# An expert FFN with tiles of 384 rows instead of 512

### Which function is being tuned?

```python
# x (16,128,40,40); 8 experts, top 2; D=128, H=512
x = x + conv_block(layernorm_c(x))             # 1x1, 3x3 experts (2 of 4 per image), 1x1, silu
t = tokens(x)                                  # 25600 tokens of 128 channels
xf = layernorm_t(t)
gate_logits = xf @ Wg + bg
top_w, top_i = top_k(gate_logits, 2)
top_w = softmax(top_w)
w_dense = sum(one_hot(top_i, 8) * top_w[..., None], axis=1)
out = 0
for e in range(8):
    h = gelu(xf @ W1[e] + b1[e])               # exact gelu, 128 -> 512
    out = out + w_dense[:, e:e+1] * (h @ W2[e] + b2[e])   # 512 -> 128
t = t + out
```

### What was edited?

TR goes from 512 to 384, so a tile has three blocks of 128 rows (NJ), a phase has 74 tiles instead of 57, and a region of blank rows is 384 rows long. PSUM and the hidden tile keep their banks and use 384 of 512 columns. The number of tiles of an expert can't be got by a shift any more: three small operations on 16 numbers are added to the tables.

```diff
--- before.py
+++ after.py
@@ -31,7 +31,7 @@
 PADW = HW + 2
 XP = 4
 
-TR = 512
+TR = 384
 NJ = TR // 128
 REGION = T + TR
 NT = (T - EF) // TR + EF
@@ -637,7 +637,7 @@
 
 
             pe.wait_ge(end1, 4)
-            psX, psY, psO = psT[:, 0:TR], (psG[:, 0:TR], psT[:, TR:2 * TR]), psK[:, 0:TR]
+            psX, psY, psO = psT[:, 0:TR], (psG[:, 0:TR], psT[:, 512:512 + TR]), psK[:, 0:TR]
 
             def three(o, lh, ll, rh, rl, start, stop):
 
@@ -660,7 +660,7 @@
                     pe.wait_ge(xl_ok, t.n + 1)
                     pe.wait_ge(w_set[t.w], 16 * (t.sets + 1))
                 wait(pe, h_ok, (t.n - 1) * NH + c + 1)
-                three(psM[:, c, :], w_part(t, 0, c), w_part(t, 1, c), xh[:, t.two, :], xl[:, t.two, :], True, True
+                three(psM[:, c, 0:TR], w_part(t, 0, c), w_part(t, 1, c), xh[:, t.two, :], xl[:, t.two, :], True, True
                       ).then_inc(h_mm, 1)
 
             def output(f, t, c):
@@ -818,7 +818,7 @@
                 act.wait_ge(h_mm, t.n * NH + c + 1)
                 if c % 2 == 0:
                     wait(act, hl_ok, (t.n - 1) * 2 + c // 2 + 1)
-                act.activation(h[:, c, :], psM[:, c, :], ACT.Gelu, bias=bias(t, c)).then_inc(h_ok, 1)
+                act.activation(h[:, c, :], psM[:, c, 0:TR], ACT.Gelu, bias=bias(t, c)).then_inc(h_ok, 1)
 
             def high(f, t):
 
@@ -829,7 +829,7 @@
             def y_bias(f, t):
                 act.wait_ge(o_mm, (t.n + 1) * NH)
                 wait(act, yo_mm, t.n)
-                act.activation(yT[:, :], psG[:, 0:TR] if t.two == 0 else psT[:, TR:2 * TR], ACT.Identity,
+                act.activation(yT[:, :], psG[:, 0:TR] if t.two == 0 else psT[:, 512:512 + TR], ACT.Identity,
                                bias=bias(t, NH)).then_inc(yT_ok, 1)
 
             def round_(f, t):
@@ -1125,8 +1125,11 @@
             dve.tensor_copy(padrow[:, :, :], base[:, :, :]).then_inc(pads_ok, 1)
             step(dve.tensor_scalar(tk[:, 0, :, :], rows_of, float(REGION), float(-EF * REGION), ALU.mult, ALU.add))
             step(dve.tensor_tensor(tk[:, 0, :, :], base[:, :, :], tk[:, 0, :, :], ALU.add))
-            step(dve.tensor_scalar(tki[:, :, :], tk[:, 0, :, :], float(TR - 1), None, ALU.add))
-            step(dve.tensor_scalar(tki[:, :, :], tki[:, :, :], TR.bit_length() - 1, None, ALU.logical_shift_right))
+            step(dve.tensor_scalar(tki[:, :, :], tk[:, 0, :, :], 127.0, None, ALU.add))
+            step(dve.tensor_scalar(tki[:, :, :], tki[:, :, :], 7, None, ALU.logical_shift_right))
+            step(dve.tensor_copy(tk[:, 1, :, :], tki[:, :, :]))
+            step(dve.tensor_scalar(tki[:, :, :], tk[:, 1, :, :], float(NJ - 1), float(-(-65536 // NJ)), ALU.add, ALU.mult))
+            step(dve.tensor_scalar(tki[:, :, :], tki[:, :, :], 16, None, ALU.logical_shift_right))
             step(dve.tensor_copy(tk[:, 1, :, :], tki[:, :, :]))
             step(dve.tensor_copy(tk[:, 2, :, :], tk[:, 1, :, :]))
             for e in range(1, EF):
```

### What does the profiler show before the change?

One profiled execution on the slowest core, in us unless ns is written; L12 is line 12 of the kernel. 1 busy time (PEld: TensorE's weight loads), 2 busy tenths in 40 slices (PEclk: granted clock), 3 DMA queues, 4 the chain that ended last, 5 costly groups with the idle time before them and its releaser, 6 DMA issues. The chain is left out here.

```text
span 1441.5 us, 24991 instructions
## 1 busy us (share of the span) xinstructions
PE 1278.0 (89%) x6822; PEld 963.8 (67%) x6822; DVE 1001.6 (69%) x3123; ACT 830.4 (58%) x1536; POOL 758.6 (53%) x873
## 2 busy tenths in 40 slices
PE   4699889999999988717999999999679999999995
PEld 2466656666666655416788888888568888888884
DVE  7557776767766567755677777777547777777774
ACT  4455455555464423305677677777457777777673
POOL 3402546442433344442567667777716666766666
PEclk9799999999999989958999999999889999999998
DMA  8402243322212121167579786758347675656550
GB/s 289 127 12 87 98 150 114 116 81 82 77 42 69 49 80 57 57 221 298 200 235 321 260 293 231 265 169 275 103 172 243 208 257 188 231 180 237 170 189 12
DMA packets 84873, 235.83 MB, mean 164 GB/s; under 512 B 37060, under 2 KB 37332, under 8 KB 76080
## 3 DMA queue, kind: packets, MB, share of 16 engines
q1 hardware_dynamic: 53104, 155.77, 32.6%
q0 software_dynamic: 31680, 79.01, 15.0%
HBM read 202.92 MB, written 89.91 MB: 203 GB/s over the span
## 5 line engine op out<-in xcount | busy, mean ns | idle before, releaser
L821 ACT ACTIVATE h<-psM,wset 128x512 f32<-128x512 f32 x456 | 300.8, 686 | 207.7 <-PE psM L504 207.6
L504 PE MATMUL psM<-xh,wset 128*128 128x512 f32 x912 | 373.1, 410 | 4.0 <-DVE xl L1157 4.0
L1169 DVE TENSOR_TENSOR hl<-h,hh 128x1024 fp32r<-128x1024 f32 x228 | 279.5, 1226 | 118.4 <-ACT hh L827 114.4
L462 POOL DMA_INDIRECT first_rows<-xr,idx x200 | 194.4, 972 | 309.6 <-DVEq L1043 254.2
L483 POOL DMA_INDIRECT second_rows<-xg x228 | 243.4, 1068 | 79.9 <-issue 79.7
L487 POOL DMA_INDIRECT out<-xg x228 | 237.5, 1042 | 82.1 <-issue 82.1
L504 PE MATMUL psM<-yp,wcur 64*128 64x320 f32 x1440 | 229.2, 462 | 9.3 <-DMA wcur<-wexp 9.3
L504 PEld LDWEIGHTS psM<-xh,wset 128*128 128x128 f32 x912 | 174.0, 191 | 41.7 <-DVE xl L1157 5.7
L504 PEld LDWEIGHTS psM<-yp,wcur 64*128 64x128 f32 x1440 | 140.5, 197 | 72.2 <-issue 33.0
L504 PE MATMUL psT<-hh,wset 128*128 128x512 f32 x456 | 185.7, 408 | 1.0 <-DVE hl L1169 1.0
L504 PE MATMUL psG<-hh,wset 128*128 128x512 f32 x456 | 184.7, 405 | 1.1 <-DVE hl L1169 1.1
(11 more groups left out here) (144 smaller groups left out, 1983.6 us busy)
## 6 DMA issues: line engine op xcount, KB each, us to landing
wset<-w_split SPq DMA_DIRECT2D x114, 1026.5 KB
xg<-first_rows SPq DMA_DIRECT2D x57, 520.0 KB, 4.6
xg<-second_rows SPq DMA_DIRECT2D x57, 520.0 KB, 3.6
X<-x SPq DMA_DIRECT2D x21, 320.0 KB, 4.2
X<-x SPq DMA_DIRECT2D x3, 1600.0 KB, 13.9
first_rows<-blank SPq DMA_DIRECT2D x9, 520.0 KB, 4.5
second_rows<-blank SPq DMA_DIRECT2D x9, 520.0 KB, 4.1
wcur<-wexp SPq DMA_DIRECT2D x32, 144.0 KB, 2.9
```

Source lines behind the costliest of these rows:

```text
L462: pool.indirect_dma_start(rows[0], bass.IndirectOffsetOnAxis(ap=idx[:, u, t:t + 1], axis=0), xr[:, u, t, :], None).then_inc(scat[u][g], 16)
L504: return pe.matmul(o, l, r, start=start, stop=stop)
L821: act.activation(h[:, c, :], psM[:, c, :], ACT.Gelu, bias=bias(t, c)).then_inc(h_ok, 1)
L1169: dve.tensor_tensor(hl[:, t.two, a:a + 2, :], h[:, a:a + 2, :], hh[:, t.two, a:a + 2, :].bitcast(F32), ALU.subtract).then_inc(hl_ok, 1)
```

### How fast was the old version?

| | us |
|---|---|
| time, median of 3 runs (1433.37 to 1439.69) | 1435.08 |
| profiled execution, its own time | 1443.35 |
| its span | 1441.5 |
| PE (matmul) busy | 1278.0 (89%) |
| DVE (VectorE) busy | 1001.6 (69%) |
| ACT (ScalarE) busy | 830.4 (58%) |
| POOL (GpSimd) busy | 758.6 (53%) |

### What did the forecast say?

TensorE was taken to set the pace in the FFN stage. 1435 - 11 (pace) - 8 (edges) - 2 (blank regions) + 2 (tables) + 3 (transfers and chains) gave about 1420 us, shaded to 1424; range 1398 to 1465.

### What happened to the run time?

The kernel needs nearly the same time, 0.43% more.

| | us |
|---|---|
| before, median of 14 runs (1431.42 to 1444.74) | 1435.68 |
| after, median of 14 runs (1436.38 to 1447.00) | 1441.96 |
| ratio after to before, 95% interval | 1.0043 (1.0023 to 1.0064) |
| profiled execution of after, its span | 1437.2 |

The kernel is 0.4% slower, some 6 us. The two profiled executions hide this: in the one of before the FFN stage began at 642.6 us (first weight load), in the one of after at 629.1, at a higher granted clock in the convolution stage (0.96 instead of 0.94 over the first 629 us), which the change doesn't touch. So the comparison is made inside the FFN stage, from the first weight load issued to the end of the last scatter: 794.3 us before (642.6 to 1436.9), 802.3 after (629.1 to 1431.4). That is 8 us more, in one trace of each kernel; the medians differ by 6.3 us, with an interval of 3 to 9.

A forecast was written before the change was run, and what follows sets the result against it.

The forecast's parts named there:

- TensorE's pace: FFN stage: a 384-column matmul takes 0.18 us, a tile 4.92 us, all tiles 728 us, 11 us less.
- Edges: Start and end of the FFN phases: smaller tiles fill and drain sooner, some 4 us a phase, 8 us less in the sum.
- filling and draining: At the phase edges smaller tiles fill and drain sooner: some 4 us a phase, 8 us less in the sum.
- shorter blank regions: Shorter regions of blank rows relieve a TensorE stall at 680 to 690 us, by perhaps 2 us.
- the wider tables: The tables become wider with 384 rows, which costs about 2 us.
- Transfers: FFN stage: 3 us more allowed for transfers and chains together, as they now run closer.
- The chain: Per tile, last GELU through cast and subtraction to xl: slack falls from 0.7 to about 0.15 us; shares the 3 us allowance.
- the same rule: Work of other engines per tile: mean time of its group less 0.13 us for 128 columns, or 0.27 for 256.
- the slower case: Matmul with weight load stays at 0.19 us, xl chain adds 0.1 a tile: 58 us more, about 1480; slower 0.28.

### Why was the prediction wrong?

Forecast were 1424 us (1398 to 1465), faster; measured were 1442, slower by 0.43%. The direction is wrong; that the time lies in the range is due to its width of 67 us and not to the sum.

**Main cause.** TensorE does its work in less time with 384 rows, but it stops being the only limit. Late loads at the changes of expert, mainly of weights (19.8 us in long rounds), and the chain of ScalarE and VectorE work that ends in xl, the low part of x (13.6 us of short waits), take 33 us, more than the 25 us that the smaller tile gives. The runs show it: with weights loaded once per slot alone the kernel of 384 rows took 1428.4 us, with xl made for 64 of its 384 columns alone 1431.8, with both 1415.9, against 1442.0 as it is and 1435 before. The same omission of weight loads in the kernel of 512 rows changed nothing (1436.7).

**TensorE's pace: the mechanism right, the gain too low.** A matmul of 384 columns was put at 0.18 us with the weight load hidden, and a tile at 4.92 us. Measured: 0.175 us between starts, 4.86 us for an unhindered tile; 148 of them are 719 us against 736 (114 tiles of 6.46), 17 us less where 11 were forecast. The Trainium skill (TensorE: Matmul & The Clock Gate, Part 2, Step-by-step) says that the next weights load while the current matmul runs; the trace agrees, as loads listed at 0.19 us start 0.175 us apart.

**Edges: filling and draining right, the small terms not.** 8 us less were expected from filling and draining and 2 less from shorter blank regions, and 2 us of cost from the wider tables. Measured: 7 us less at the edges beyond TensorE's own work, 0.7 in the stall at the start of phase 0, and no cost from the tables. VectorE's work on them grew from 10.1 to 12.1 us, but in both kernels the first weight load was issued 3.3 to 3.4 us after the last scatter of the convolution stage.

**Transfers: the step that failed.** "I allow 3 us for transfers and chains that now run closer." It was mis-sized by a factor of ten: 33 us, of which late loads are 20 and the chain 13. For the loads two numbers of the old trace were not set side by side. A weight load was issued 10.0 us (median) before its first use, and that lead is counted in tiles: two tiles less the time until the slot is free. With 4.86 us tiles it became 7.1 to 7.3 us where nothing was late; one such load, issued at 826.16, released its matmul only 8.5 us later, though with almost nothing else in flight a weight load was in after 4.3 us. And the load stays at 1 MB while the tile that pays for it shrinks. While an expert's four loads run, a tile of the first phase moves about 1.05 + 0.40 + 0.40 = 1.85 MB (weights, rows in, rows out) in 4.86 us, an estimated 381 GB/s; with 512 rows it is 2.12 MB in 6.46 us, 328. The trace shows 321 GB/s in such a stretch of the kernel before (760 to 780 us), with TensorE never waiting, and 340 in one of the kernel after (826 to 835), with TensorE waiting. How much is lead and how much rate was shown in part: with 512 rows and each weight load issued later, which cut its lead to 7.0 us and that of the rows from 10.9 to 8.0, 5.4 us of long rounds appeared in the first of the two FFN phases and none in the second, where 384 rows have 13.5 and 6.3. Taking the rate away alone was not tried. The Trainium skill (DMA: Bandwidth & Descriptors, Bandwidth) gives 6.15 us of transfer for a 1 MB load issued from GpSimd. Here the loads were issued from SyncE, and the one with almost nothing else in flight was in sooner, 4.3 us after its issue.

**The chain: seen, priced too low.** It was said that the chain from the last GELU to xl would keep 0.15 us of slack per round, and only the 3 us that it shares with the transfers were charged for it. The other members came out near their estimates (xl 0.55 us, hl 0.96, GELU 0.58 for 0.56), but the cast took 0.72 us on average, where the same rule (its former 0.85 less 0.27) gives 0.58. These 0.14 us alone use up the slack. Rounds were 0.03 to 0.33 us too long in 83 of 126. The cast is also what tells late rounds from punctual ones: in all five kernels of 384 rows that were run every wait for xl (147 in the stretches of 600 us compared) followed a cast of 0.68 us or more, and none followed one of the 317 casts under 0.63. In the slower case that the prediction names, 58 us more, this chain was charged with 0.1 us a tile, which is what was measured (13.6 us on 148 tiles); it hung there on a slower matmul, though, which did not come.

**The gains do not just add.** Loading the weights only once per slot gave 13.6 us in time where long rounds held 19.8, as the short waits rose from 13.6 to 17.6 us. The short xl alone gave 10.2; both together gave 26.1.

### What carries over to other kernels?

When the bounding engine gets faster per tile, recompute every lead that is counted in tiles (prefetch distance, slots) in microseconds, and the rate of any transfer whose size does not shrink with the tile, over the stretch where it runs and not over the mean. A chain on other engines with a forecast slack below the spread of its members will be paid for in many rounds; charge it. And to see waits of under 0.2 us on a pipelined TensorE, count instructions per window, as its busy time can't show them.

### What did the runs show of the hardware?

- A cast of 128x768 (fp32 to fp32r, SBUF to SBUF) on VectorE took about 0.56 us in many rounds and 0.63 to 0.81 in most others. What tells them apart is whether a GpSimd scatter ended while the cast ran: this holds for all but 6 of 598 casts in five kernels of 384 rows; the reason is not shown. In the kernel of 384 rows with one weight load per slot 60 of 61 casts between 700 and 1000 us were long, 40 of them about 0.80 us, and in all 60 a scatter ended and the next one started. With the scatters ordered behind another tile's cast 30 of 60 were long: a scatter ended in every one of them and none started; the 30 short ones lay wholly within one scatter. With the short xl as well as the one load 57 of 61 took 0.56 us, 56 of them wholly within one scatter. The subtractions took 0.96 us in all these kernels.
- A wait for xl cost TensorE more than the wait. After a matmul that had waited the next one started 0.27 to 0.28 us later instead of 0.175; wait and restart together cost 0.23 us on average (50 waits in the kernel with one load per slot).
- A weight load of 1.05 MB was in 4.3 us after its issue with almost nothing else in flight, and 8.5 us after it in a stretch of 340 GB/s.
- Less DMA traffic (257 to 160 GB/s, 512 rows) changed nothing in the duration of ScalarE's and VectorE's work or the pace of TensorE: 1488 matmuls and transposes in 300 us in both.
